# Bilinear pair projection of a recommendation tower: split, stacked float32r halves replaced by native float32 row tiles in whole-batch steps

### What does this kernel compute?

```python
e = jnp.stack([tbl_0[ids[:, 0]], ..., tbl_39[ids[:, 39]]], axis=1)   # (512, 40, 32)
xi = x[:, idx_i, :]
xj = x[:, idx_j, :]
t = jnp.einsum('bpe,pef->bpf', xi, W)
p = jnp.einsum('bpf,bpf->bp', t, xj)
h = p @ dense_w + dense_b
mu = jnp.mean(h, axis=-1, keepdims=True)
var = jnp.mean(jnp.square(h - mu), axis=-1, keepdims=True)
out = (h - mu) * jax.lax.rsqrt(var + LN_EPS) * gamma + beta
...
h = jnp.concatenate([z, dense_ctx], axis=1)
h = jnp.maximum(h @ W_top1 + b_top1, 0.0)
h = jnp.maximum(h @ W_top2 + b_top2, 0.0)
y = h @ W_top3
```

### Which lines change?

W (128 partitions x 55 blocks x 128) and x stay as they are loaded or transposed, in float32; all code for splitting, spreading and stacking goes. Each field's projection uses the 32 rows of the array on which its features lie. A step covers the whole batch (512 columns), except for the last group, J = 9, which is done in two halves: 45 steps of 512 and 20 of 256. The first two projections of a step share one PSUM bank pair that is not doubled; the other two have two. Each step has two products on VectorE. The gathers come in the order of the groups, whole batch each, the last group in halves. The first half's top begins after its sums, one piece after each step, and what is left over is put ahead of the second half's. The top's first layer also uses four row tiles, its input copied four times.

```diff
-        ORDER = [(half, J, I) for half in range(HALVES) for J in range(G) for I in range(J + 1)]
+        STEPS = [(J, I, 0, B) for J in range(G - 1) for I in range(J + 1)]
+        STEPS += [(G - 1, I, half * BH, BH) for half in range(HALVES) for I in range(G)]
+        NS = len(STEPS)
+        FIRST = [STEPS.index((j, 0, 0, B if j < G - 1 else BH)) for j in range(G)]
+        HALF_END = [NS - G - 1, NS - 1]
...
+        TURNS = [(g, 0, BT) for g in range(G - 1)] + [(G - 1, half * TH, (half + 1) * TH) for half in range(HALVES)]
+        TURN_AT = {FIRST[g] - 2: g for g in range(2, G)}
+        TURN_AT[FIRST[G - 1] + G - 2] = G
...
+        PIECES = ([("sums",), ("center",), ("variance",), ("scale",), ("turn",)] +
+                  [("layer1", c) for c in range(L1)] + [("layer2", c) for c in range(L2)] + [("layer3",)])
+        START_PIECES = HALF_END[0] + LAG
+        PIECES_AFTER = {START_PIECES + n: piece for n, piece in enumerate(PIECES) if START_PIECES + n < NS}
+        LATE = PIECES[len(PIECES_AFTER):]
...
+        END = [(0, *p) for p in LATE] + [(1, *p) for p in PIECES]
...
         def _(pool):
             pool.wait_ge(ids_in, 16)
+            for k, (g, t0, t1) in enumerate(TURNS):
+                for t in range(t0, t1):
                     for r in range(R):
                         pool.indirect_dma_start(
+                            emb[:, g, t, r * E:(r + 1) * E], None, tables[g * R + r],
+                            bass.IndirectOffsetOnAxis(ap=ids_sb[:, g * R + r, t:t + 1], axis=0),
+                        ).then_inc(gathered[k], 16)
...
         def _(dve):
...
+            for s, (J, I, col, n) in enumerate(STEPS):
 
                 dve.wait_ge(t_ready, s + 1)
                 if I == 0:
 
+                    dve.wait_ge(x_kept, J + 1 + (col > 0))
                 if s >= PRODS:
 
                     dve.wait_ge(summed, s - PRODS + 1)
+                x = xT[:, J:J + 1, col:col + n]
+                dve.tensor_tensor(prod[:, s % PRODS, 0:2, 0:n], first_ps[:, :, 0:n],
+                                  x.to_broadcast([P, 2, n]), ALU.mult).then_inc(prod_ready, 1)
+                more = units(J, I) - 2
+                dve.tensor_tensor(prod[:, s % PRODS, 2:2 + more, 0:n], second_ps[s % 2][:, 0:more, 0:n],
+                                  x.to_broadcast([P, more, n]), ALU.mult).then_inc(prod_ready, 1)
...
         def _(pe):
+            def turn(k):
+                g, t0, t1 = TURNS[k]
...
+                pe.wait_ge(gathered[k], 16 * R * (t1 - t0))
+                for t in range(t0, t1):
+                    last = pe.transpose(turn_ps[:, t * P:(t + 1) * P], emb[:, g, t], ident[:])
                 last.then_inc(turned, 1)
...
+            turn(0)
+            turn(1)
+            for s, (J, I, col, n) in enumerate(STEPS):
...
+                pe.wait_ge(x_kept, I + 1 + (col > 0 and I == G - 1))
                 if s >= 2:
 
+                    pe.wait_ge(prod_ready, prods_done(s - 2))
+
+                def project(q, bank_of):
+                    rows = slice(q * E, (q + 1) * E)
+                    return pe.matmul(bank_of, w_sb[rows, BLOCK0[J] + I, :], xT[rows, I, col:col + n], start=True, stop=True)
+
+                for q in range(2, units(J, I)):
+                    project(q, second_ps[s % 2][:, q - 2, 0:n])
+                if s >= 1:
+
+                    pe.wait_ge(prod_ready, prods_done(s - 1) - 1)
+                for q in range(2):
+                    last = project(q, first_ps[:, q, 0:n])
                 last.then_inc(t_ready, 1)
                 if s == LAG:
 
+                    pe.wait_ge(dense_in, 16 * R)
                 if s >= LAG:
                     sum_step(s - LAG)
+                for g in turn_at(s):
+                    turn(g)
                 for piece in pieces_after(s):
                     top(0, *piece)
```

More of the change, by code:

```diff
@@ L26 @@
 G = F // R
-ROWS_OF = [sum(range(1, j + 1)) for j in range(G)]
+BLOCK0 = [sum(range(1, j + 1)) for j in range(G)]
 NBR = G * (G + 1) // 2
@@ L31, with build @@
 TH = BH // P
-CR = 4
-NC = -(-NBR // CR)
-RAW = 4
+L1, L2 = N1 // P, N2 // P
 PRODS = 3
 LAG = 2
[L37 to L44, removed]
+def build(nc, ids, tables, w_nat, w_dense, dense_b, ln_scale, ln_shift, ctx_in, w1, b1,
+          w2, b2, w3, ident_in, sel_in, out):
+    fp32, i32 = mybir.dt.float32, mybir.dt.int32
     ALU, ACT, AX = mybir.AluOpType, mybir.ActivationFunctionType, mybir.AxisListType
@@ L80, in build @@
[L80 to L90, removed]
+        prod = sb("prod", [P, PRODS, R, B])
+        ident = sb("ident", [P, P])
+        a1 = sb("a1", [P, HALVES, L1, BH])
+        w2_sb = sb("w2_sb", [P, L1, N2])
+        a2 = sb("a2", [P, L2, BH])
+        hT = sb("hT", [P, BH])
+        catT = sb("catT", [P, BH])
+        w1_sb = sb("w1_sb", [P, P])
@@ L92, in build @@
         sel = sb("sel", [P, D])
         db_sb = sb("db_sb", [P, 1])
[L94 to L98, removed]
+        gcol = sb("gcol", [P, 1])
+        bcol = sb("bcol", [P, 1])
+        b1_sb = sb("b1_sb", [P, L1])
+        b2_sb = sb("b2_sb", [P, L2])
+        w3_sb = sb("w3_sb", [P, L2])
         h_sb = sb("h_sb", [P, TH, D])
@@ L104, in build @@
         eps = sb("eps", [P, 1])
[L105 to L110, removed]
-        ids_in = sem("ids_in")
[L113 to L120, removed]
+        cat = sb("cat", [P, BT, R, D + CTX])
+        y_sb = sb("y_sb", [1, HALVES, BH])
+        first_ps = psum("first_ps", [P, 2, B])
+        second_ps = [psum(f"second_ps{i}", [P, 2, B]) for i in range(2)]
+        turn_ps = psum("turn_ps", [P, B])
+        hT_ps = psum("hT_ps", [P, B])
+        ids_in = sem("ids_in")
         ident_in_sb = sem("ident_in_sb")
-        consts_in = sem("consts_in")
+        w_in = [sem(f"w_in{j}") for j in range(G)]
+        dense_in = sem("dense_in")
         top_in = sem("top_in")
+        gathered = [sem(f"gathered{k}") for k in range(G + 1)]
         memset_done = sem("memset_done")
-        high_ready = sem("high_ready")
-        x_split = sem("x_split")
-        high_kept = sem("high_kept")
         turned = sem("turned")
-        xT_kept = sem("xT_kept")
-        spread_x = sem("spread_x")
         x_kept = sem("x_kept")
@@ L151, in build @@
         block = ctx.enter_context(nc.Block())
-        NG = HALVES * G
-        NS = HALVES * NBR
-        ORDER = [(half, J, I) for half in range(HALVES) for J in range(G) for I in range(J + 1)]
[L158 to L204, removed]
@@ L206, in build @@
-        CONSTS = 16 * R
-        TOP = 16 * 10
-        def blocks(I, J):
-            return R if I < J else R - 1
[L213 to L223, removed]
@@ L224, in build, with units @@
-        PIECES_AFTER |= {HALF_END[0] + LAG + len(NORMALISE) + PAUSE + EVERY * c: piece for c, piece in enumerate(BETWEEN)}
+        STEPS = [(J, I, 0, B) for J in range(G - 1) for I in range(J + 1)]
[3 more added lines that the diff above has]
+        HALF_END = [NS - G - 1, NS - 1]
+        def units(J, I):
+            return R if I < J else R - 1
@@ L233, in layer1_bank, with bank @@
-        def layer1_bank(half, c):
-            return top_ps[:] if half == 0 else t_ps[c // 2][:, 2 * (c % 2), :]
+        END = [(0, *p) for p in LATE] + [(1, *p) for p in PIECES]
+        LN = 3
+        TOP = 16 * 10
+        def bank(half, k):
+            if half == 0:
+                return turn_ps[:, 0:BH]
+            return [first_ps[:, 0], first_ps[:, 1], second_ps[0][:, 0], second_ps[0][:, 1], second_ps[1][:, 0],
+                    second_ps[1][:, 1]][k][:, 0:BH]
         def layer2_bank(half, c):
-            return top_ps[:] if half == 0 and c == 0 else x_ps[c][:, 0, :]
@@ L240, in y_bank @@
-        def y_bank(half):
-            return hT_ps[0:1, 0, :] if half == 0 else top_ps[0:1, :]
+            return bank(half, L1 + c)
         @block.sync
@@ L245, in _ @@
             sp.dma_start(ids_sb[:], ids).then_inc(ids_in, 16)
[L246 to L255, removed]
@@ L257, in _ @@
[L257 to L264 removed]
+            sp.dma_start(ident[:], ident_in).then_inc(ident_in_sb, 16)
@@ new lines, in _ @@
+            for j in range(G):
+                sp.dma_start(w_sb[:, BLOCK0[j]:BLOCK0[j] + j + 1].rearrange("p k c -> p (k c)"),
+                             w_nat[:, BLOCK0[j] * P:(BLOCK0[j] + j + 1) * P]).then_inc(w_in[j], 16)
+                if j == 1:
+                    for r in range(R):
+                        sp.dma_start(wd_sb[r * E:(r + 1) * E].rearrange("p k d -> p (k d)"),
+                                     w_dense[r:r + 1, :].to_broadcast([E, NBR * R * D])).then_inc(dense_in, 16)
@@ L265, in _ @@
+            for dst, src in ((sel[:], sel_in), (db_sb[:], dense_b), (gcol[:], ln_scale), (bcol[:], ln_shift),
+                             (w1_sb[:], w1), (b1_sb[:], b1), (w2_sb[:], w2.rearrange("(k p) n -> p k n", p=P)),
+                             (b2_sb[:], b2), (w3_sb[:], w3)):
                 sp.dma_start(dst, src).then_inc(top_in, 16)
```

(146 more changed lines are left out.)

174 lines of the change are left out of this document (33 added, 141 removed).

### What did one profiled run look like?

How to read it: one execution, slowest core, us unless ns; L and a number is a source line. 1 busy time by engine, 2 the same in 40 slices (tenths; PEclk the granted TensorE clock), 3 DMA queues, 4 the chain that set the end, 5 groups by cost and what they waited for, 6 DMA issues and landing times.

```text
span 236.4 us, 4062 instructions
## 1 busy us (share of the span) xinstructions
PE 205.9 (87%) x1560; PEld 123.2 (52%) x1560; DVE 172.0 (73%) x217; ACT 98.4 (42%) x194; POOL 153.3 (65%) x164
## 2 busy tenths in 40 slices
PE   0898696989698999999977599869979999999996
PEld 0666564754354545555545165454545565655463
DVE  4598494699767989999935257837859898989810
ACT  5669789744414314040265041513515140413052
POOL 4777777777777777777777777777777777400000
PEclk9999798899979999999975757967999999999999
DMA  5453369240010000000000000000000000000000
GB/s 177 130 141 106 103 136 215 45 107 15 15 14 14 13 17 14 11 18 14 17 11 14 14 14 14 14 14 14 15 14 14 15 15 12 14 0 3 0 0 0
DMA packets 9412, 9.07 MB, mean 38 GB/s; under 512 B 4113, under 2 KB 7569, under 8 KB 9266
## 3 DMA queue, kind: packets, MB, share of 16 engines
q1 hardware_dynamic: 4274, 6.19, 9.8%
q0 software_dynamic: 5120, 2.63, 6.6%
HBM read 8.81 MB, written 0.00 MB: 37 GB/s over the span
## 4 chain that ended last, share of the span: by engine, by line
POOL 55%; PE 23%; issue 18%; DMA 2%; DVE 1%; ACT 0%; POOLq 0%; DVEq 0%
POOL emb L285 55%; PE t_ps L617 8%; PE hT_ps L530 7%; PE x_ps L569 2%; PE top_ps L569 1%; DMA emb<-tbl,ids_sb 1%; PE x_ps L515 1%; PE t_ps L559 1%; DMA ids_sb<-ids 1%; DVE prod L485 1%; PE x_ps L501 1%; PE top_ps L559 1%; PE top_ps L577 0%; PE hT_ps L577 0%; PE top_ps L543 0%
## 5 line engine op out<-in xcount | busy, mean ns | idle before, releaser
L285 POOL DMA_INDIRECT emb<-tbl,ids_sb x160 | 153.1, 957 | 50.9 <-issue 48.5
L485 DVE TENSOR_TENSOR prod<-t_ps,xT 128x1024 f32<-128x1024 f32 (+1 forms) x110 | 128.2, 1174 | 27.7 <-PE t_ps L617 27.1
L617 PE MATMUL t_ps<-x_stack,w_stack 128*128 128x256 f32 x420 | 83.1, 322 | 1.2 <-ACT x_stack L306 0.9
L617 PEld LDWEIGHTS t_ps<-x_stack,w_stack 128*128 128x128 f32 x420 | 61.4, 204 | 33.9 <-issue 17.4
L530 PE MATMUL hT_ps<-prod,wd_sb 128*16 128x256 f32 x840 | 73.0, 406 | 0.1
L306 ACT ACTIVATE x_stack<-x_ps 64x512 fp32r<-64x512 f32 x80 | 47.3, 591 | 17.2 <-PE x_ps L515 15.7
L594 PE MATMUL t_ps<-x_stack,spread 128*128 128x512 f32 (+1 forms) x56 | 25.5, 456 | 12.4 <-ACT w_stack L366 6.5
L298 ACT ACTIVATE emb_parts<-emb_high 128x256 fp32r<-128x256 f32 x20 | 8.3, 416 | 49.0 <-DVE emb_high L427 49.0
L596 PE MATMUL t_ps<-x_stack,spread 128*128 128x512 f32 (+1 forms) x56 | 24.4, 436 | 0.0
L530 PEld LDWEIGHTS hT_ps<-prod,wd_sb 128*16 128x16 f32 x840 | 14.6, 96 | 16.5 <-issue 2.7
L594 PEld LDWEIGHTS t_ps<-x_stack,spread 128*128 128x128 f32 x56 | 12.2, 218 | 18.9 <-ACT x_stack L361 9.0
(11 more groups left out here) (48 smaller groups left out, 58.6 us busy)
## 6 DMA issues: line engine op xcount, KB each, us to landing
early<-w_nat SPq DMA_DIRECT2D x13, 256.0 KB, 2.7
emb<-tbl,ids_sb POOLq DMA_INDIRECT x160, 2.3
wd_sb<-w_dense SPq DMA_DIRECT2D x4, 440.0 KB, 8.3
early<-w SPq DMA_DIRECT2D x1, 512.0 KB
early<-w_nat SPq DMA_DIRECT2D x1, 192.0 KB
ids_sb<-ids SPq DMA_DIRECT2D x1, 80.0 KB, 1.9
emb_high<-ident_in SPq DMA_DIRECT2D x1, 64.0 KB, 1.9
w_sb<-w SPq DMA_DIRECT2D x1, 64.0 KB
```

What stands on the lines that cost most here:

```text
L285: pool.indirect_dma_start(emb[:, g % RING, t, r, :], None, tables[f], bass.IndirectOffsetOnAxis(ap=ids_sb[:, f, half * TH + t:half * TH + ...
L485: dve.tensor_tensor(prod[:, s % PRODS, 0:n, :], t_ps[s % 2][:, 0:n, :], xT[:, g % XT:g % XT + 1, :].to_broadcast([P, n, BH]), ALU.mult).th ...
L617: last = pe.matmul(t_ps[s % 2][:, q, :], w_stack[:, q, row, :], x_stack[:, I, q, :], start=True, stop=True)
```

### How long did it take before?

| what | value |
| --- | --- |
| time, median of 3 runs (lowest to highest) | 238.07 us (238.0 to 238.43) |
| span of the profiled execution (its first to its last instruction) | 236.4 us |
| TensorE matmuls busy | 205.9 us, 87% of the span |
| VectorE busy | 172.0 us, 73% |
| GpSimd busy | 153.3 us, 65% |
| ScalarE busy | 98.4 us, 42% |
| chain of work that ended last | 55% GpSimd, 23% TensorE, 18% issue |

### Faster or slower?

The edit cost 11.3% of the run time.

The changed kernel takes 265.34 us (265.17 to 265.55) against 238.25 us before on the same chip, a ratio of 1.1135 with a 95% interval of 1.1117 to 1.1153. The span of its profiled execution is 263.7 us, 27.3 us more than before.

What follows compares the result with a forecast made beforehand. Gathers, then VectorE's products with TensorE adding, were taken to pace the end: group 8 ends at 215 us, group 9 at 247, then a tail of about 7 and 12 us; span 266, predicted 266 us, range 252 to 286.

Steps and rivals of the forecast that it cites:

- The gathers keep their pace: Whole kernel: 160 gathers still leave every 1.26 us, hiding the gain from removing the W and x splits.
- The last but one group is landed, turned and copied near 188.7 us: Group 8, complete only after 144 gathers, about 16 x 1.26 us before the last, is ready near 188.7 us.
- Row tiles overlap about threefold: TensorE projections: row tiles overlap like column tiles, about threefold, so a step's projection costs about 1.2 us.
- A whole step costs 2.7 us: Whole-batch step: about 1.2 us projection, 1.1 sums, plus waits on the single first bank; estimated 2.7 us.
- The last group takes 32 us: Group 9's twenty half steps, with 3 us of first-half normalisation between them, run from 215 to 247 us.
- The tail, from the last product to the end, is 19 us: After the products: first half's layer2 and layer3 ahead of centering, about 7 us, then 12 us as before.
- row tiles that do not overlap: Rival in the TensorE projections: a step costs 4.7 us and the kernel about 330; no separate chance given.
- the gathers' gap of 0.30 us: Rival: freed engines remove the gathers' 0.31 us gap, group 8 ready near 144 us, end near 233; faster 3%.

### Why the prediction held, and where it did not

The main cause of the 27 us is the order of the work, not the native float32 projections. In whole-batch order the groups with the most steps come last and late. TensorE waited for a gather for the last time at 164 us (0.2 us, for the eighth of the ten groups); from there to the last product at 241.4 us it never waited for one again. When the last gather had landed (201.6 and 2.4, 204.0 us), two whole steps (512 examples) and twenty half steps (256), the work of 24 half steps, had still to start. In the kernel before thirteen half steps were left at that point (205.8 us), and its last product ended at 223.0 us. The rows of the changed kernel (the transposes of the eighth group; the first products from 204.5 us on), then of the kernel before (the products from 206 us on; the first of the 14 had begun at 205.0):

```profile
164.22 0.63 PE L315 MATMUL turn_ps<-ident,emb 128*128 128x128 f32 x4 [0.20 <-DMA emb<-tbl,ids_sb]
...
L292 DVE TENSOR_TENSOR prod<-first_ps,xT x22: 680/692/1224, 205.5 to 240.4; 128x512 f32<-128x512 f32 x20, 128x1024 f32<-128x1024 f32 x2
```

```profile
L485 DVE TENSOR_TENSOR prod<-t_ps,xT x14: 947/1224/1226, 205.0 to 222.1; 128x1024 f32<-128x1024 f32 x12, 128x768 f32<-128x768 f32 x2
```

With the order put back to half by half, all steps at 256 examples, and row tiles, bank pairs and the leftovers at the end kept, the kernel took 252.64 us instead of 265.34. With the order, the use of the banks, the place of the transposes and the overlap of the tail all put right, the native row tiles took 238.11 us, a ratio of 1.0008 (0.9986 to 1.0030) to the kernel before. No run had the split projections in whole-batch order, or another step size in the same order.

Point by point:

- The gathers keep their pace, so the saved splits bring nothing: held. The last gather started at 201.6 us (203.5 before), TensorE waited 85 us for gathers in the changed kernel, and without the splits, but with order and tail put right, the kernel took 238.11 us against 238.19.
- The last but one group is landed, turned and copied near 188.7 us: mis-sized. It was there at 185.41. The forecast counted the landing (2.3 us) from the end of a gather's 0.94 us on GpSimd; it runs from the start, as the group's last gather started at 181.67 and its transposes 2.5 us later, at 184.14. The gathers also ran up to 1.9 us ahead of those before. That the group's products started at 188.35 is a coincidence: the group before it, forecast to end at 190 us, ended at 187.71 and held them.
- Row tiles overlap about threefold: held roughly. The page "TensorE: Matmul & The Clock Gate" of the Trainium skill, section "Part 3: Packing small matmuls — row/col tiling", gives 3.07 for four row tiles of 512 columns; this trace agrees in kind. Eight matmuls of 256 columns on four row tiles, in a step where the bank was already free, ran from 229.74 to 230.45 us, 0.71 us; sixteen untiled ones took 3.72, so eight 1.86, a factor of 2.6. These are the rows of that step in the changed kernel's timeline:

```profile
229.74 0.48 PE L400 MATMUL second_ps<-xT,w_sb 32*128 32x256 f32 x2
229.75 0.48 PE L400 MATMUL first_ps<-xT,w_sb 32*128 32x256 f32 x2
...
230.06 0.38 PE L400 MATMUL second_ps<-xT,w_sb 32*128 32x256 f32 x2
230.07 0.38 PE L400 MATMUL first_ps<-xT,w_sb 32*128 32x256 f32 x2
```

- A whole step costs 2.7 us, 2.3 of TensorE's work and the rest waits on the single first bank pair: mis-sized. It measured 2.45 us; the group that was forecast to end at 215 us ended at 209.8 (its last product starts at 209.12 and takes 0.68). The wait on the pair is real: with the pairs used in turn a whole step took 2.26 us, a half step 1.34 instead of 1.50, and the kernel 2.8 us less. So the wait came to 0.19 us in a whole step, where the forecast left 0.4 for it.
- The last group takes 32 us, 3 of them for the normalisation: held, 31.4 (210.0 to 241.4). The price of a half step in it, 1.45 us by that sum, was not worked out from any row.
- The tail, from the last product to the end, is 19 us, 7 for the first half's leftovers (its layer2 and layer3) and 12 as before: the first part held (6.8 us), the second was mis-sized. From centering to the end it took 14.5 us, because TensorE, busy 1.03 of 3 us there, lost its clock: the granted clock fell to 0.59, and a layer2 of 3.72 us took 6.19. The sum also left out 1.0 us between the last product and the first leftover (241.42 to 242.42), mostly the last steps' dense-layer sums. Interleaving the leftovers with the normalisation gave 258.37 us, with the layer2 back at 3.72. The same page of the Trainium skill, section "Part 1: The HAM clock gate", says that the clock is set by how busy TensorE has been recently, between 1.2 and 2.4 GHz; these rows agree.

So the products were forecast 5.6 us too late (247 against 241.4) and the tail 3.3 us too short (19 against 22.3). The two errors partly cancelled, and the span of 266 that was worked out met one of 263.7; the time is 265.34 us, for 267 in the working and 266 in the forecast. That it came within 1 us is in part luck; the course of the loss, late groups and then a longer tail, was right. Of the two rivals, row tiles that do not overlap (330 us) did not occur, and the gathers' gap of 0.30 us stayed although VectorE's busy time fell to 129.7 us and ScalarE's to 15.4.

The measured parts do not add exactly: the tail reordered (7.0 us), the pairs in turn (2.8) and the order half by half (12.7), each alone, come to 22.5 us, and the three together, with another tail, brought 19.7 (245.63 us). The place of the transposes (2.4 to 3.7 us) was tried only in the half-by-half order.

### What carries over to other kernels?

Where inputs arrive at a fixed pace, ask of an order how much work is still undone when the last, or the last but one, piece lands; larger steps that save busy time can lose more there than they save. Work that was taken out of a stage that waits for data was worth nothing here, although for ScalarE it was most of its busy time (98.4 to 15.4 us). Keep independent work for the gaps of the last dependent chain: here it hid its own time and kept TensorE's clock up (3.72 us instead of 6.19 for the same sixteen matmuls). And when a group starts at the forecast time, look at what held it: here its data had been there for 3 us.

### What did the hardware show unexpectedly?

- In the tail, one stretch in which TensorE was busy about a third of the time (1.03 of 3.0 us) was followed by a granted clock of 0.63 and 0.59, and 2.5 us were lost on sixteen matmuls (6.19 against 3.72). With the stretch filled (4.39 of 5.58 and 4.44 of 5.60 us busy) the clock stayed at 1.00 in two kernels.
- The gathers' pace hardly depended on the other engines' load: VectorE's busy time fell from 172.0 to 129.7 us and ScalarE's from 98.4 to 15.4, and a gather still took 944 ns and 0.30 us of gap.
- A product of 1024 shows 1.22 us on VectorE, but back to back with the pairs in turn the next one started 1.13 us after it, so two took 2.26 us.
